# Casts of the probabilities all on ScalarE, sums straight out of PSUM, and the attention output split head by head

## The edit

ScalarE now casts all six parts of a head's probabilities (`HIGHS = 6`), VectorE none. VectorE adds the two parts of each half of a head's result straight from PSUM; ScalarE's copy to SBUF and its buffer `c32` go. The normalised output is split into high and low after each head (256 columns) instead of after each fourth (1024), into `o_h` and `o_l`, which now have two buffers of a group each. The moves of a group's low half, and the turns of group 14, come one head earlier. In the two scale computations at the start, TensorE's steps sit one to three chunks further on.

```diff
-ACT_HIGH = 27 * P
-HIGHS = 5
+HIGHS = 6
...
+                if c == 4:
                     pe.wait_ge(s_wmax, 1)
                     max_to_rows(pe, WV, WV + 1, banks[7])
-                if c == 4:
+                if c == 6:
                     pe.wait_ge(s_id, 13)
                     diagonal_to_all(pe, 0, WV, WV + 1, banks[7])
...
-                        if (t, n, c) == (5, 1, 3):
+                        if (t, n, c) == (5, 1, 6):
                             diagonal_to_all(pe, 1, QK[0], QK[0] + 2, banks[0])
...
-        o_h = words(23128, 512).bitcast(F16)
+        o32 = words(17920, 512).rearrange("p (k t d) -> p k t d", k=2, t=QT)
+        o_l = words(18432, 1024).bitcast(F16).rearrange("p (k n) -> p k n", k=2)
+        o_h = words(27232, 1024).bitcast(F16).rearrange("p (k n) -> p k n", k=2)
...
 def attn_pool(pool):
-            def group_low(g):
-                wait(pool, s_oh, g + 1)
...
-                nc.gpsimd.tensor_tensor(o_l, o32[:, g % 2].rearrange("p t h d -> p (t h d)"), o_h,
-                                        ALU.subtract).then_inc(s_ol, 1)
+            def head_low(n):
+                wait(pool, s_oh, n + 1)
+                if n % 4 == 0:
+                    wait(pool, s_om[1], 16 * (n // 4 - 1))
+                nc.gpsimd.tensor_tensor(in_group(1, n), o32[:, n % 2], in_group(0, n), ALU.subtract).then_inc(s_ol, 1)
...
                 if n >= 1:
                     low(n - 1, 2)
+                if n >= 3:
+                    head_low(n - 3)
                 if n >= 2:
                     normalise(n - 2)
                 low(n, 0)
                 low(n, 1)
-                if n < LAST and high_group(n - 1) is not None:
-                    group_low(high_group(n - 1))
...
 def attn_act(act):
-            def copy_pv(n, half):
...
-            def group_high(g):
...
+            def head_high(n):
+                wait(act, s_norm, n + 1)
+                if n % 4 == 0:
+                    wait(act, s_om[0], 16 * (n // 4 - 1))
+                act.activation(in_group(0, n), o32[:, n % 2], ACT.Copy).then_inc(s_oh, 1)
...
                 exps(n, 0)
-                if n >= 2:
-                    copy_pv(n - 2, 1)
                 exps(n, 1)
...
                 exps(n, 5)
-                if high_group(n) is not None:
-                    group_high(high_group(n))
+                if n >= 2:
+                    head_high(n - 2)
                 exps(n, 6)
                 high(n, 3)
                 exps(n, 7)
-                if n >= 1:
-                    copy_pv(n - 1, 0)
+                high(n, 4)
                 exps(n, 8)
-                high(n, 4)
+                high(n, 5)
...
 def attn_dve(dve):
-            def high(n):
-                wait(dve, s_exp, UNITS * (n + 1))
-                nc.vector.tensor_copy(p_h[:, n % 2, ACT_HIGH:], p32[:, ACT_HIGH:]).then_inc(s_hid, 1)
-
-            def sum_parts(n):
-                for half in range(2):
-                    wait(dve, s_c[half], n + 1)
+            def sum_parts(n, half):
+                wait(dve, s_pv, QT * n + 4 * (half + 1))
                 wait(dve, s_norm, n - 1)
...
                 maxima(0, 2)
-                if n >= 1:
-                    high(n - 1)
-                maxima(2, 3)
                 if n >= 2:
-                    sum_parts(n - 2)
-                maxima(3, 4)
+                    sum_parts(n - 2, 1)
+                maxima(2, 4)
...
-                maxima(6, NSEG)
+                maxima(6, 9)
+                if n >= 1:
+                    sum_parts(n - 1, 0)
+                maxima(9, NSEG)
```

More of the change, by code:

```diff
@@ L805, in build @@
         p_l = words(13312, 4608).bitcast(F16).rearrange("p (k n) -> p k n", k=2)
-        o32 = words(17920, 2048).rearrange("p (k t h d) -> p k t h d", k=2, t=QT, h=4)
-        o_l = words(19968, 512).bitcast(F16)
+        o32 = words(17920, 512).rearrange("p (k t d) -> p k t d", k=2, t=QT)
+        o_l = words(18432, 1024).bitcast(F16).rearrange("p (k n) -> p k n", k=2)
+        o_h = words(27232, 1024).bitcast(F16).rearrange("p (k n) -> p k n", k=2)
         xf = words(24664, 1536).rearrange("p (k n) -> p k n", k=3)
-        c32 = words(27224, 1040).rearrange("p (k t c) -> p k t c", k=2, t=QT)
         y_last = words(4096, 4608).rearrange("p (k n) -> p k n", k=9)
@@ L829, in build @@
         s_msk = sem("diagonal_unit_masked")
-        s_hi = sem("probs_high_act_ready")
-        s_hid = sem("probs_high_dve_ready")
+        s_hi = sem("probs_high_ready")
         s_lop = sem("probs_low_pool_ready")
         s_pv = sem("pv_tile_ready")
-        s_c = [sem(f"pv_half_copied{k}") for k in range(2)]
-        s_osum = sem("head_parts_summed")
+        s_c = [sem(f"pv_half_summed{k}") for k in range(2)]
         s_norm = sem("head_normalised")
@@ L847, in build, with in_group @@
         Q_LAST = O_PIECES
-        def high_group(n):
-            return (n - 6) // 4 if n >= 6 and n % 4 == 2 else None
         def moved_group(n):
+            if n >= 6 and n % 4 == 2:
+                return (n - 6) // 4, 0
             if n >= 7 and n % 4 == 3:
-                return (n - 7) // 4, 0
-            if n >= 8 and n % 4 == 0:
-                return (n - 8) // 4, 1
-            return None
+                return (n - 7) // 4, 1
+            return None
+        def in_group(part, n):
+            return (o_h, o_l)[part][:, n // 4 % 2].rearrange("p (t h d) -> p t h d", t=QT, h=4)[:, :, n % 4, :]
         def turned_group(n):
@@ L1335, in move_group @@
             def move_group(g, r):
-                src = (o_h, o_l)[r]
-                wait(sp, (s_oh, s_ol)[r], g + 1)
+                src = (o_h, o_l)[r][:, g % 2]
+                wait(sp, (s_oh, s_ol)[r], 4 * g + 4)
                 if g < 10:
@@ L1394, in attn_sync @@
             wait(sp, s_hi, HIGHS * PAIRS)
-            wait(sp, s_hid, PAIRS)
             wait(sp, s_lop, 2 * CHUNKS * PAIRS)
@@ L1427, in low @@
                 for h in range(2):
-                    wait(pool, s_hi, HIGHS * n + min(2 * c + h + 1, HIGHS))
-                    if c == 2 and h == 0:
-                        wait(pool, s_hid, n + 1)
+                    wait(pool, s_hi, HIGHS * n + 2 * c + h + 1)
                     cs = slice(c * CW + h * (CW // 2), c * CW + (h + 1) * (CW // 2))
@@ L1435, in normalise @@
             def normalise(n):
[L1436 to L1441, removed]
+                for half in range(2):
+                    wait(pool, s_c[half], n + 1)
+                wait(pool, s_oh, n - 1)
+                wait(pool, s_ol, n - 1)
+                nc.gpsimd.tensor_tensor(o32[:, n % 2], osum[:, n % 2],
                                         rsum[:, n % 2].unsqueeze(2).to_broadcast([P, QT, HD]),
                                         ALU.mult).then_inc(s_norm, 1)
-            def group_low(g):
-                wait(pool, s_oh, g + 1)
-                wait(pool, s_om[1], 16 * min(g, BY_PE))
-                wait(pool, s_ot, 2 * (g - BY_PE))
-                nc.gpsimd.tensor_tensor(o_l, o32[:, g % 2].rearrange("p t h d -> p (t h d)"), o_h,
-                                        ALU.subtract).then_inc(s_ol, 1)
+            def head_low(n):
[3 more added lines that the diff above has]
+                nc.gpsimd.tensor_tensor(in_group(1, n), o32[:, n % 2], in_group(0, n), ALU.subtract).then_inc(s_ol, 1)
             for n in range(PAIRS):
@@ L1462, in attn_pool @@
                     low(n - 1, 2)
-                if n == LAST:
-                    group_low(high_group(n - 1))
+                if n >= 3:
+                    head_low(n - 3)
                 if n >= 2:
@@ L1469, in attn_pool @@
                 low(n, 1)
-                if n < LAST and high_group(n - 1) is not None:
-                    group_low(high_group(n - 1))
             low(LAST, 2)
+            head_low(LAST - 2)
             normalise(LAST - 1)
+            head_low(LAST - 1)
             normalise(LAST)
-            group_low(PAIRS // 4 - 1)
+            head_low(LAST)
         def attn_act(act):
-            def copy_pv(n, half):
[L1479 to L1482, removed]
-            def group_high(g):
[L1485 to L1489, removed]
+            def head_high(n):
[3 more added lines that the diff above has]
+                act.activation(in_group(0, n), o32[:, n % 2], ACT.Copy).then_inc(s_oh, 1)
             def group_out(g, part, bank):
@@ L1504, in exps @@
                 if u % CHUNK == 0:
-                    wait(act, s_hi, HIGHS * (n - 1) + min(2 * c + 2, HIGHS))
-                    if c == 2:
-                        wait(act, s_hid, n)
+                    wait(act, s_hi, HIGHS * (n - 1) + 2 * c + 2)
                     wait(act, s_lop, 2 * (CHUNKS * (n - 1) + c + 1))
@@ L1512, in high @@
             def high(n, h):
-                at, end = h * (CW // 2), min((h + 1) * (CW // 2), ACT_HIGH)
+                at, end = h * (CW // 2), (h + 1) * (CW // 2)
                 wait(act, s_exp, UNITS * n + (end + 511) // 512)
```

(39 more changed lines are left out.)

## The computation

```python
q, k, v = (split_heads(xn @ w) for w in (wq, wk, wv))     # xn = layernorm(x)
q, k = rotary(q), rotary(k)
scores = where(causal, einsum('bqhd,bkhd->bhqk', q, k) / sqrt(32), min)
attn = einsum('bhqk,bkhd->bqhd', softmax(scores), v).reshape(b, s, d) @ wo
w = (unpack_4_bit(W_q) - zero) * scale                      # groups of 64
out = x + attn + xn @ w.T
```

## Baseline

| | |
|---|---|
| median of 3 runs | 1275.4 us (1274.32 to 1275.85) |
| profiled execution, its own time | 1273.86 us |
| its span | 1272.0 us |
| TensorE matmul busy | 1244.6 us (98%) |
| VectorE busy | 1006.6 us (79%) |
| ScalarE busy | 747.7 us (59%) |
| GpSimd busy | 833.5 us (66%) |
| granted TensorE clock in 500 to 1100 us | 1.00 |
| attention loop, busy of 200 us (800 to 1000): GpSimd | 91.92 + 92.38 us |

### One profiled run, no edit

One profiled execution on the slowest core, in us unless ns is written; L12 is line 12 of the kernel. 1 busy time (PEld: TensorE's weight loads), 2 busy tenths in 40 slices (PEclk: granted clock), 3 DMA queues, 4 the chain that ended last, 5 costly groups with the idle time before them and its releaser, 6 DMA issues.

```text
span 1272.0 us, 28532 instructions
## 1 busy us (share of the span) xinstructions
PE 1244.6 (98%) x10631; PEld 679.3 (53%) x10631; DVE 1006.6 (79%) x2288; ACT 747.7 (59%) x1295; POOL 833.5 (66%) x570
## 2 busy tenths in 40 slices
PE   8999999999999999999999999999999999999999
PEld 5444444444444446555655655655555565565544
DVE  7766788899995678888898888889888888988221
ACT  5553122132321178888878877877887787887610
POOL 2243333333342169899999999999999999999800
PEclk9999999999999999999999999999999999999999
DMA  8769736365732156686753333443583563432151
GB/s 321 188 136 212 208 111 204 101 188 168 215 116 88 57 80 76 93 132 83 120 170 105 99 101 109 131 135 112 147 179 110 150 160 100 110 95 71 51 174 50
DMA packets 198921, 167.16 MB, mean 131 GB/s; under 512 B 100736, under 2 KB 158592, under 8 KB 198784
## 3 DMA queue, kind: packets, MB, share of 16 engines
q1 hardware_dynamic: 182464, 149.60, 47.3%
q10 hardware_dynamic: 16320, 15.73, 3.9%
HBM read 95.68 MB, written 55.71 MB: 119 GB/s over the span
## 4 chain that ended last, share of the span: by engine, by line
PE 83%; DVE 6%; issue 4%; ACT 3%; SPq 2%; DMA 1%; POOL 0%; DVEq 0%; ACTq 0%
PE bank L236 9%; PE bank L237 9%; PE bank L238 9%; PE bank L1274 9%; PE bank L1276 9%; PE bank L1275 9%; PE bank L891 8%; PE bank L1657 8%; PE bank L1685 6%; DVE arena L911 3%; PE bank L1686 3%; DMA arena<-in_L_attn_wv 1%; PE bank L680 1%; PE bank L682 1%; PE bank L681 1%
## 5 line engine op out<-in xcount | busy, mean ns | idle before, releaser
L1432 POOL TENSOR_TENSOR arena<-arena 128x768 f16<-128x768 f32 x384 | 621.6, 1648 | 68.9 <-ACT arena L1517 48.9
L908 DVE CUSTOM_DVE_ANT_0 bank<-bank,arena 128x128 f32<-128x128 f32 (+3 forms) x512 | 242.1, 500 | 79.5 <-PE bank L891 78.9
L1510 ACT ACTIVATE arena<-bank 128x512 f32<-128x512 f32 x448 | 263.0, 588 | 52.3 <-PE bank L1657 51.3
L1517 ACT ACTIVATE arena<-arena 128x768 f16<-128x768 f32 (+1 forms) x320 | 248.4, 776 | 6.1
L236 PE MATMUL bank<-wslot,xnT_h 128*128 128x512 f16 x632 | 239.7, 379 | 1.4 <-DVE arena L1590 1.4
L238 PE MATMUL bank<-wslot,xnT_l 128*128 128x512 f16 x632 | 238.8, 378 | 0.0
L237 PE MATMUL bank<-wslot,xnT_h 128*128 128x512 f16 x632 | 238.5, 377 | 0.0
L891 PE MATMUL bank<-arena 96*128 96x512 f16 (+3 forms) x768 | 223.0, 326 | 15.5 <-DVE arena L911 12.2
L1657 PE MATMUL bank<-arena 98*128 98x128 f16 (+3 forms) x1152 | 219.4, 271 | 0.9 <-DMA arena<-arena 0.4
L1073 POOL TENSOR_TENSOR arena<-arena 128x512 f32<-128x512 f32 x32 | 50.5, 1579 | 227.5 <-DVE arena L1139 227.4
L1274 PE MATMUL bank<-xnT_h,arena 128*128 128x512 f16 x512 | 194.1, 379 | 0.0
(11 more groups left out here) (131 smaller groups left out, 1691.1 us busy)
## 6 DMA issues: line engine op xcount, KB each, us to landing
arena<-in_L_attn_x SPq DMA_DIRECT2D x34, 256.0 KB, 3.0
arena<-v_scr SPq DMA_DIRECT2D x64, 130.0 KB, 2.5
q_scr<-arena ACTq DMA_DIRECT2D x64, 128.0 KB
w_scr<-arena SPq DMA_DIRECT2D x32, 256.0 KB, 3.3
arena<-q_scr SPq DMA_DIRECT2D x64, 128.0 KB, 2.6
arena<-k_scr SPq DMA_DIRECT2D x64, 128.0 KB, 2.5
wslot<-w_scr SPq DMA_DIRECT2D x16, 512.0 KB, 4.3
y_scr<-arena SPq DMA_DIRECT2D x32, 256.0 KB, 2.1
```

Of the source, the lines that this page charges most:

```text
L1432: nc.gpsimd.tensor_tensor(p_l[:, n % 2, cs], p32[:, cs], p_h[:, n % 2, cs], ALU.subtract).then_inc(s_lop, 1)
L1510: act.activation(p32[:, 512 * u:512 * u + 512], src, ACT.Exp, scale=scales[n % H // HG]).then_inc(s_exp, 1)
```

## On the chip

Change in run time: -1.0%.

The changed kernel takes 1263.2 us (1260.4 to 1264.5) against 1274.9 us; the ratio is 0.9897 with a 95% interval of 0.988 to 0.9914. The forecast was 1252 us, 1247 to 1261. The profiled execution is the shortest of the four: a span of 1258.3 us against 1272.0.

The account below looks back on a forecast made before the run. The prediction took TensorE's matmuls to set the pace in the attention loop. From 1275.4 us it took 22 us for the collision in 14 heads and 1 us for the shorter last group: 1252 us, range 1247 to 1261.

Parts of the forecast that it names:

- main term: Attention loop: VectorE's cast no longer collides with GpSimd's 2.12 us group subtract; 14 heads x 1.58 = 22 us gone.
- Wrong step 1: Attention loop: ScalarE's extra half microsecond per head from the added cast fits in its waits for TensorE.
- Wrong step 2: Start: TensorE's later steps may save a wait and may delay the scale of wv; nothing counted.
- Wrong step 3: End of the attention: the shorter last group gives about 1 us.
- GpSimd's load: Attention loop: subtracts of 0.6 us each; GpSimd needs about 10.85 us in every head, inside TensorE's 11.25.
- VectorE's new sums: Attention loop: two half sums from PSUM cost VectorE no more than the dropped cast and 0.66 us sum.
- The other way round: Attention loop: ScalarE falls behind in every head, 0.5 us in 64 heads, 32 us: 1285 us; chance of slower 0.05.

## Looking back

### Why the forecast was right in its main term and 11 us too low in all

**The main cause of the gain: VectorE's cast got out of GpSimd's way.** The prediction said that GpSimd's 2.12 us subtract holds VectorE's cast (2.59 us instead of 0.75), that TensorE loses 1.58 us to it in each of 14 groups, and that 22 us would go. This was right. All 14 slow heads (12.8 to 12.9 us) are gone, and TensorE's wait for score maxima fell from 12.2 to 0.2 us. With the cast and VectorE's sums moved but the long subtract kept, the kernel took 1261.3 us, as fast as the whole change on that chip (1261.7), with 11.24 us heads across the subtract. With the cast put back on VectorE and all else changed, it took 1274.7 us with the cast behind VectorE's half sum and 1275.9 us ahead of it, no more than 0.15% from the kernel before. So it is the cast's move that pays; the split head by head, which the prediction named beside it, does not by itself, nor do the sums out of PSUM together with it. The Trainium skill says the same of such a pair in "SBUF — State Buffer", section "Who interferes with whom": a cast on VectorE can enter a mode that needs the port pair it shares with GpSimd, and whichever of the two issues first holds the pair for its whole instruction while the other is blocked. The traces agree where GpSimd was first: in the kernel before, all 14 casts that met the long subtract ended 0.61 to 0.62 us behind it.

**Wrong step 1: "ScalarE gets about half a microsecond more per head, which its waits for TensorE should hold."** The size was right: from 900 to 1000 us ScalarE was busy 80.9 us before and 88.5 us after, which is 9.4 and 9.95 us a head. That its waits hold it is true of the later heads, 11.24 us each, but not of the first sixteen, where ScalarE also casts a value piece. Two full casts of the probabilities (0.84 us each) now stand at the end of a head, and the value cast queues behind the second. VectorE's evacuation and TensorE's next chunk wait for it: 11.69 us in place of 11.24 in 13 steps and 1.3 us in the one before, some 7 us. With the value cast moved ahead of the last cast, the same fourteen steps took 156.7 us and not 163.4. The rows of the forecast were from the middle of the loop, where no value piece is cast.

**Wrong step 2: nothing net for TensorE's later steps at the start.** They cost 1.7 us, counted from TensorE's first product to the transpose of head 2's maxima (446.18 us before, 447.90 after, 446.15 with the steps back in their old places). VectorE waits 2.5 us for the later step before it can form the scale of wv, in place of 0.5, and TensorE's waits for wv's low half grew from 0.8 to 3.9 us. It was spared two waits, of 1.3 and 1.2 us, and got a new one of 0.9 us at 106.9 us, whose cause the trace doesn't show. The prediction named the wait and the delay and put a price on neither. In two other runs with the old places TensorE waited 2.2 us in place of 1.3 for the maximum of wv, and the same stretch took 447.0 and 447.1 us; against those the later steps cost only 0.8 to 0.9 us. Together, the start and the early heads back in order gave 1253.3 us beside 1261.7: 8.3 us. That is within 1.3 us of the forecast.

**Wrong step 3, small: 1 us from the shorter last group.** From the last transpose of maxima to the end the kernel before took 95.05 us and the changed one 95.42. TensorE is busy for 91.9 and 92.1 us of it, so a shorter chain on the other engines had next to nothing to give back.

**The range.** Right were GpSimd's load (0.67 us for a head's subtract against 0.6 estimated, 0.36 us idle left) and that VectorE's new sums fit (two of 0.39 us with their reciprocals, for one of 0.66 and a cast of 0.75). In the two profiled executions the account closes: 22.6 us for the slow heads and 1.1 us for two short stalls gained, against 7.2 us in the early heads, 2.1 us at the start, 0.3 us around heads 43 to 45 and 0.4 us at the end, leave 13.7 us. The medians are only 11.7 us apart. A second trace of the changed kernel was 1.7 us longer, most of it behind loads that arrived later; whether the missing 2 us came in the same way is not shown.

**The other way round**, that ScalarE falls behind in all 64 heads, came true in the first quarter of them only.

### What to carry to other kernels

In this kernel a cast on VectorE that met a GpSimd instruction cost GpSimd's remaining time and 0.62 us more (2.59 us in place of 0.75), and where the two engines also waited for each other's data, with GpSimd's stream split head by head, they formed a loop whose sum was the period (11.63 us a head against TensorE's 11.24). Add such a loop up and compare it with the bounding engine's period before splitting the long instruction or moving it. When work moves to an engine with idle time, check the stretches where that engine has other duties, and where in its order the instruction stands that somebody waits for: an earlier place in the queue recovered here what a quarter of the heads had lost.

### What the runs showed of the hardware that was not expected

The hold worked per instruction: with GpSimd's subtract of a group moved earlier in its stream, the cast fell among six subtracts that follow each other without a gap (some 1.6 us each) and got in after 0.25 us, and the six then took 10.18 us in place of 9.66. A cast held at the end of GpSimd's stream ended some 0.62 us behind its last instruction, whether it was held for half a microsecond or for 1.9 us. A long GpSimd instruction did no harm by its length to TensorE where no cast met it: across a subtract of 2.14 us heads took 11.24 and 11.25 us. VectorE's sums from SBUF in the kernel before took 0.64 to 0.66 us in the 63 heads where GpSimd was at work, and 0.70 us in the only one where it was idle; the Trainium skill's "SBUF — State Buffer", section "Who interferes with whom", says that on trn2 such a reduction never contends, and this trace agrees.
